# Row statistics kept beside the rows, and band matrices loaded as interleaved strips

**Trace summary.** How to read it: one execution, slowest core, us unless ns; L and a number is a source line. 1 busy time by engine, 2 the same in 40 slices (tenths; PEclk the granted TensorE clock), 3 DMA queues, 4 the chain that set the end, 5 groups by cost and what they waited for, 6 DMA issues and landing times. The chain is left out here.

```text
span 9536.2 us, 227064 instructions
## 1 busy us (share of the span) xinstructions
PE 7608.3 (80%) x63295; PEld 6796.0 (71%) x63295; DVE 7432.4 (78%) x22922; ACT 5111.4 (54%) x14354; POOL 6520.8 (68%) x8672
## 2 busy tenths in 40 slices
PE   4999999989899999989457587877877888367676
PEld 3888888888888888888446466666666666256444
DVE  4999999989898898989714689989989989615322
ACT  2666666678888888888400155445445445300122
POOL 2777777767777777777421698888888889322443
PEclk9999999999999999999756799999999999756666
DMA  5222222223333333333133699899898898232899
GB/s 214 75 75 71 75 75 71 75 77 105 100 105 99 103 103 104 102 103 105 44 85 90 236 325 310 306 322 313 305 319 313 306 321 306 96 91 83 346 400 384
DMA packets 1039338, 1701.80 MB, mean 178 GB/s; under 512 B 224241, under 2 KB 554609, under 8 KB 1001329
## 3 DMA queue, kind: packets, MB, share of 16 engines
q1 hardware_dynamic: 906864, 1232.71, 39.5%
q10 hardware_dynamic: 82432, 308.59, 8.8%
q0 software_dynamic: 49152, 151.04, 4.1%
HBM read 1238.83 MB, written 452.04 MB: 177 GB/s over the span
## 5 line engine op out<-in xcount | busy, mean ns | idle before, releaser
L1686 PE MATMUL ps_conv<-cv_parts,cv_band 128*128 128x127 f16 (+1 forms) x12288 | 1519.8, 228 | 311.5 <-DMA cv_band<-bands 191.4
L1686 PE MATMUL ps_conv<-cv_signs,cv_band 128*128 128x127 f16 (+1 forms) x12288 | 1516.0, 227 | 5.5 <-issue 5.5
L1686 PEld LDWEIGHTS ps_conv<-cv_parts,cv_band 128*128 128x128 bf16 x12288 | 1002.1, 102 | 513.1 <-issue 221.7
L1686 PEld LDWEIGHTS ps_conv<-cv_signs,cv_band 128*128 128x128 f16 x12288 | 998.8, 102 | 6.1 <-issue 6.1
L845 PE MATMUL ps_queries<-ctx,qa_qt 128*128 (+1 forms) x4096 | 834.5, 349 | 191.9 <-ACT qa_qt L900 113.1
L1820 DVE SCALAR_TENSOR_TENSOR cv_x<-ps_conv,unscale,cv_x 128x128 f32<-128x128 f32 x2048 | 836.1, 478 | 174.0 <-PE ps_conv L1686 153.9
L1735 ACT ACTIVATE cv_parts<-cv_norm 128x512 f16<-128x512 f32 x512 | 322.8, 631 | 1181.8 <-POOL cv_norm L1938 1174.7
L845 PEld LDWEIGHTS ps_queries<-ctx,qa_qt 128*128 128x128 f32 x4096 | 683.4, 196 | 296.6 <-issue 137.5
L1936 POOL TENSOR_TENSOR cv_norm<-cv_x,cv_mean 128x512 f32<-128x512 f32 x512 | 790.5, 1544 | 98.2 <-DVE cv_parts L1874 80.6
L886 ACT ACTIVATE qa_qp<-qa_qb,qa_bias,qa_sc 128x128 f32<-128x128 f32 x2048 | 841.9, 491 | 9.2 <-POOL qa_bias L980 9.2
L248 PE MATMUL ps_keys<-wk,ka_x 128*128 128x192 f32 x4096 | 841.8, 328 | 0.0
(11 more groups left out here) (286 smaller groups left out, 21246.5 us busy)
## 6 DMA issues: line engine op xcount, KB each, us to landing
cv_band<-bands SPq DMA_DIRECT2D x1024, 594.0 KB, 6.0
ka_x<-in_x SPq DMA_DIRECT2D x128, 1024.0 KB, 4.8
qa_x<-in_x SPq DMA_DIRECT2D x128, 1024.0 KB, 5.1
x_rows<-qa_x SPq DMA_DIRECT2D x512, 256.0 KB, 2.3
cv_x<-x_rows ACTq DMA_DIRECT2D x256, 512.0 KB, 6.3
x_rows<-cv_x ACTq DMA_DIRECT2D x256, 512.0 KB, 6.8
tc_x<-x_rows SPq DMA_DIRECT2D x512, 256.0 KB, 9.0
out<-tc_o POOLq DMA_DIRECT2D x512, 256.0 KB, 6.2
```

The costliest lines, as they stand in the source:

```text
L1686: last = nc.tensor.matmul(out[:, to], weights.bitcast(BF16) if kind == 0 else weights, moving, start=dy == 1 and step == 0, stop=dy == 2 a ...
```

**Starting point.**

| what | us |
|---|---|
| time before, median of 3 (lowest, highest) | 9526.78 (9522.05, 9535.74) |
| the profiled execution, and its span | 9537.82, 9536.2 |
| keys and queries | about 150 to 4520 of the span |
| first expert block | about 4520 to 5300 |
| convolution | about 5300 to 8150 |
| second expert block, transposition | about 8150 to 9536 |
| in 5300 to 8150: 24,528 recorded band matmuls, busy | 3337.8 for the sum of their groups |
| in 5300 to 8150: transposes and gate matmuls of PE, busy | 288.6 and 478.6 |

**Reference program.**

```python
# layer 0: kernelised attention over normalised channels, then an expert block over tokens
x = x + _L0_conv_ref(_ln_c(x), w1, b1, w2, b2, wa, ba, proj)
t = _to_tokens(x)                       # (16, 16384, 128)
t = t + _L0_ffn_ref(_ln_t(t), gate_w, gate_b, weight1, weight2)
x = _from_tokens(t, x)
# layer 1: two depthwise 3x3 convolutions, then an expert block
xn = _ln_c(x)                           # eps 1e-6, over the channels of a point
x = x + dwconv(ste_sign(xn), weight) + dwconv(xn, ste_sign(weight))
t = _to_tokens(x)
t = t + _L1_ffn_ref(_ln_t(t), ...)      # eps 1e-5, over the channels of a token
x = _from_tokens(t, x)

def _ffn_ref(x, ...):                   # 64 experts pick 8 tokens of each image
    probs = softmax(x @ gate_w.T + gate_b, axis=tokens)
    vals, idx = top_k(probs, 8)
    pooled = sum of the 8 gathered rows, weighted by vals
    out = gelu(pooled @ weight1) @ weight2
    return zeros.at[idx].add(out * vals)
```

**Patch.** The queries store each row of x1 as 130 floats: two statistics (twice the mean, and the variance with the epsilon of the tokens' norm) ahead of the 128 values. The first expert block gathers and writes 130 floats too, and computes the two statistics of the rows that it changes. The convolution reads them with the image; the statistics and deviations of its own are gone, and the reciprocal roots are made by 3 Newton steps on VectorE (13 dependent operations of 64 columns, twice an image) where GpSimd raised to a power. The 18 band matrices of a unit are interleaved (element by element) in SBUF, so that a row holds only 34 nonzero-bearing steps of 18 values for a block of 32 rows: four DMAs of 32 x 1224 bytes load a unit, the rest of the buffer stays zero, and a matmul reads its weights with a step of 18 elements. The table in device memory has 64 records of 20,480 elements where it had 128 of 152,576; it is filled once, ahead of the keys, and the 128 DMAs during the keys are gone.

```diff
-                        write_band(sp, k, i * LAP + s)
...
-def row_deviation(nc, pool, g, k, i, s):
+def row_deviation(nc, pool, g, k, i, s, rows):
 
     gp = nc.gpsimd
     until(pool, g.stats, i, s + 1)
@@ -626,6 +626,7 @@
 
     def done(m):
         until(pool, g.dev, i, 8 * s + m)
+    gp.tensor_tensor(rows[:, :, 0], bn[:, :, 1], bn[:, :, 4], ALU.add)
...
-    gp.tensor_tensor(w[:, 1, :], w[:, 0, :], w[:, 3, :], ALU.add).then_inc(g.dev.sem, 1)
+    gp.tensor_tensor(rows[:, :, 1], w[:, 0, :], w[:, 3, :], ALU.add).then_inc(g.dev.sem, 1)
     done(6)
-    gp.tensor_tensor(g.rs[:, s % 2, :], w[:, 1, :], k.neg_half[:, 0:4], ALU.pow).then_inc(g.dev.sem, 1)
+    gp.tensor_tensor(g.rs[:, s % 2, :], rows[:, :, 1], k.neg_half[:, 0:4], ALU.pow).then_inc(g.dev.sem, 1)
...
-                    if live(RO):
-                        i2, s2 = at(i, s, RO)
-                        until(sp, rows, i, 2 * (s - RO) + 2)
+                    if live(RO + ST):
+                        i2, s2 = at(i, s, RO + ST)
+                        until(sp, rows, i, 2 * (s - RO - ST) + 2)
+                        settle(sp)
+                        until(sp, g.rn.dev, i, 8 * (s - RO - ST) + 6)
                         settle(sp)
                         sp.dma_start(sink[bass.ds(i2 // 2, 1), bass.ds(i2 % 2, 1), s2, :, :, :]
-                                     .rearrange("b j x y d -> (b j x) y d"), x1[:, s2 % 8, :, 0:C]).then_inc(stored[s2 % 8], 16)
+                                     .rearrange("b j x y d -> (b j x) y d"), x1[:, s2 % 8, :, 0:R1]).then_inc(stored[s2 % 8], 16)
...
-                        g = G[:, 4 * b:4 * b + 4, :].rearrange("p q d -> p (q d)")
-                        v.tensor_tensor(g, ps[:, 2 + b % 2, :], g, ALU.add).then_inc(added, 1)
+                        g = G[:, 4 * b:4 * b + 4, wide_row]
+                        made = v.tensor_tensor(g, ps[:, 2 + b % 2, :].rearrange("p (q d) -> p q d", q=4), g, ALU.add)
+                        made.then_inc(added if layer else rowed, 1)
+                        if layer == 0:
+                            dve.wait_ge(rowed, 4 * b + 1)
+                            for q in range(4):
+                                last = v.bn_stats(bn[:, 4 * b + q, :], G[:, 4 * b + q, wide_row])
+                            last.then_inc(rowed, 1)
+                            dve.wait_ge(rowed, 4 * b + 2)
+                            s4 = bn[:, 4 * b:4 * b + 4, :]
+                            w4 = w[:, 0:3, 4 * b:4 * b + 4]
+                            v.tensor_tensor(G[:, 4 * b:4 * b + 4, 0], s4[:, :, 1], s4[:, :, 4], ALU.add)
+                            v.tensor_tensor(w4[:, 0, :], s4[:, :, 1], s4[:, :, 4], ALU.subtract)
+                            v.scalar_tensor_tensor(w4[:, 1, :], s4[:, :, 2], 1e-5 * C, s4[:, :, 5], ALU.add, ALU.add).then_inc(rowed, 1)
+                            dve.wait_ge(rowed, 4 * b + 3)
+                            v.scalar_tensor_tensor(w4[:, 2, :], w4[:, 0, :], 0.25, w4[:, 0, :], ALU.mult, ALU.mult).then_inc(rowed, 1)
+                            dve.wait_ge(rowed, 4 * b + 4)
+                            v.scalar_tensor_tensor(G[:, 4 * b:4 * b + 4, 1], w4[:, 1, :], 1.0 / C, w4[:, 2, :], ALU.mult, ALU.add) \
+                                .then_inc(added, 1)
...
-BAND = W + 4
-RECORD = 152576
 UNITS = C // 2
-FILLS = 32
+MATS = 2 * TAPS
+BLOCK = 32
+STRIP = (BLOCK + 2) * MATS
+RECORD = 20480
+FILLS = 8
...
-                act.wait_ge(k.zeroed, 16 * FILLS)
...
-                sp.dma_start(k.tap_rows, table[:, :, :, :].rearrange("c k y d -> c (k y d)")).then_inc(spread, 16)
+                sp.dma_start(tap_rows, table[:, :, :, :].rearrange("c d k y -> c (d k y)")).then_inc(spread, 16)
                 sp.wait_ge(spread, 16)
-                sp.dma_start(k.wrow[:, :], k.tap_rows.rearrange("c n -> (c n)").rearrange("(a n) -> a n", a=1)
-                             .broadcast_to([128, C * 27])).then_inc(spread, 16)
-                sp.wait_ge(spread, 32)
-
-
-def write_band(sp, k, c):
-
-    at = k.bands[bass.ds(c, 1), 1:1 + 128 * (TAPS * BAND + 1)].rearrange("a (x r) -> (a x) r", r=TAPS * BAND + 1)
-    sp.dma_start(at[:, 0:TAPS * BAND].rearrange("x (m q) -> x m q", q=BAND)[:, :, 0:3],
-                 k.wrow[:, :].rearrange("x (c n) -> x c n", c=C)[:, bass.ds(c, 1), :].rearrange("x a (m d) -> x (a m) d", d=3),
-                 allow_slow_non_contiguous=True).then_inc(k.banded, 16)
+                for h in range(2):
+                    sp.dma_start(unit_rows.rearrange("u (d h m) -> u d h m", d=3, h=2)[:, :, h, :],
+                                 tap_rows.rearrange("(u h) (d m) -> u h d m", h=2, d=3)[:, h, :, :],
+                                 allow_slow_non_contiguous=True).then_inc(spread, 16)
+                sp.wait_ge(spread, 48)
+                sp.wait_ge(zeroed, 16 * FILLS)
+                shifted = k.bands[:, 0:BLOCK * (STRIP + MATS)].rearrange("u (r e) -> r u e", r=BLOCK)
+                sp.dma_start(shifted[:, :, 0:3 * MATS], unit_rows.rearrange("(a u) e -> a u e", a=1)
+                             .broadcast_to([BLOCK, UNITS, 3 * MATS]), allow_slow_non_contiguous=True).then_inc(k.banded, 16)
...
-        X = sb("cv_x", [128, 2, 128, C])
+        X = sb("cv_x", [128, 2, 128, R1])
...
-        band = sb("cv_band", [128, 4, 2, TAPS * BAND], F16)
+        band = sb("cv_band", [128, 4, W + 2, MATS], F16)
...
                 def load_band(i, unit):
                     until(sp, conv, i, unit + 1 - 4)
                     settle(sp)
-                    sp.dma_start(band[:, unit % 4, :, :], k.bands[2 * unit:2 * unit + 2, 0:128 * TAPS * BAND]
-                                 .rearrange("c (x r) -> x c r", r=TAPS * BAND)).then_inc(band_in[unit % 4], 16)
+                    for block in range(128 // BLOCK):
+                        rows, first = slice(BLOCK * block, BLOCK * block + BLOCK), BLOCK * block
+                        sp.dma_start(band[rows, unit % 4, first:first + BLOCK + 2, :].rearrange("r q m -> r (q m)"),
+                                     k.bands[unit, 0:BLOCK * STRIP].rearrange("(r e) -> r e", r=BLOCK)).then_inc(band_in[unit % 4], 16)
...
-                                    m = 3 * kind + dy
-                                    weights = band[:, unit % 4, n, BAND * m + 2:BAND * m + 2 + W]
+                                    weights = band[:, unit % 4, 1:1 + W, TAPS * n + 3 * kind + dy]
...
-                    def statistics2(pair):
-                        dve.wait_ge(x_in[pair], (i + 2) * 16)
-                        for y in range(8):
-                            last = v.bn_stats(bn2[:, 8 * (pair % 4) + y, :], X[:, 1 - par, 8 * pair + y, :])
-                        last.then_inc(stats2.sem, 1)
-
-                    def deviation2(batch):
-                        rows = slice(32 * batch, 32 * batch + 32)
-                        m = mean[:, 1 - par, rows]
-                        until(dve, stats2, i + 1, 4 * batch + 4)
-                        v.tensor_tensor(m, bn2[:, :, 1], bn2[:, :, 4], ALU.add).then_inc(dev2.sem, 1)
-                        v.tensor_tensor(w2[:, 0, :], bn2[:, :, 1], bn2[:, :, 4], ALU.subtract).then_inc(dev2.sem, 1)
-                        v.scalar_tensor_tensor(w2[:, 1, :], bn2[:, :, 2], 1e-6 * C, bn2[:, :, 5], ALU.add, ALU.add) \
-                            .then_inc(dev2.sem, 1)
-                        until(dve, dev2, i + 1, 6 * batch + 2)
-                        v.tensor_scalar(m, m, 0.5, None, ALU.mult).then_inc(dev2.sem, 1)
-                        v.scalar_tensor_tensor(w2[:, 2, :], w2[:, 0, :], 0.25, w2[:, 0, :], ALU.mult, ALU.mult) \
-                            .then_inc(dev2.sem, 1)
-                        until(dve, dev2, i + 1, 6 * batch + 5)
-                        until(dve, pow2, i + 1, batch)
-                        v.scalar_tensor_tensor(v2[:, :], w2[:, 1, :], 1.0 / C, w2[:, 2, :], ALU.mult, ALU.add) \
-                            .then_inc(dev2.sem, 1)
+                    def roots2(half):
+                        rows, q = slice(64 * half, 64 * half + 64), 1 - par
+                        n = ROOT_STEPS * half
+
+                        def done(made):
+                            nonlocal n
+                            n += 1
+                            made.then_inc(root2.sem, 1)
+                            until(dve, root2, i + 1, n)
+
+                        for pair in range(8 * half, 8 * half + 8):
+                            dve.wait_ge(x_in[pair], (i + 2) * 16)
+                        m, y = mean[:, q, rows], rs2[:, q, rows]
+                        v.tensor_scalar(m, X[:, q, rows, 0], 0.5, None, ALU.mult)
+                        done(v.tensor_scalar(v2[:, :], X[:, q, rows, 1], 9e-6, None, ALU.subtract))
+                        done(v.tensor_scalar(bits[:, :], v2[:, :].bitcast(U32), 1, None, ALU.logical_shift_right))
+                        done(v.tensor_copy(guess[:, :], bits[:, :]))
```

(82 more changed lines are left out.)

24 lines of the change are left out of this document (11 added, 13 removed).

**After the run.** Faster: a run takes 1.7% less time than it did.

The changed kernel took 9362.22 us (median of four runs, 9353.80 to 9370.65) beside 9530.6 us of the kernel before on the same chip: a ratio of 0.9825, 95% interval [0.9813, 0.9837], or 168 us less. The profiled execution has a span of 9357.0 us where the one before had 9536.2.

What follows compares the result with a forecast made beforehand. The prediction put the start, the convolution (no engine alone the limit, three relieved) and added statistics work on the path that sets the end: 9527 - 100 - 350 + 50 = 9127, predicted as 9130 us, range 8960 to 9900.

Steps and rivals of the forecast that it cites:

- The start: First 150 us, before the key pass: 39 MB of band-table zeros become 2.6 MB, taking 100 us off.
- The convolution, the step that failed: Convolution, 2850 us in two windows: relieving three engines makes it about 2430 us, 420 less, of which 350 are counted.
- the 88%: Convolution: VectorE and GpSimd, at 2100 to 2150 us of work, stay busy for the 88% reached before, giving about 2430 us.
- the price of the Newton steps: Convolution: 32 Newton chains of 14 short operations add an estimated 100 us of VectorE work.
- the bands as a relief: Convolution: band strips of 157 KB a unit instead of 594 end the 190 us that PE waited for bands.
- The other side: Convolution: strided weight loads double the 55 ns matmul pitch, stage 3470 us, kernel about 10,090 us; chance a quarter.
- The small terms: First expert stage: statistics on VectorE add some 40 us; the queries' store: an extra GpSimd operation adds perhaps 10 us.

**Why the prediction was right in its direction and too high in its size.**

**The main cause of the measured outcome**, 168 us less, is that the convolution no longer computes row statistics on VectorE. With the statistics part of the change alone (statistics stored with the rows, Newton steps, old bands) the kernel took 9370.75 us beside 9532.84 before it, ratio 0.9834 [0.9813, 0.9856], against 0.9825 [0.9813, 0.9837] for the whole change; the convolution went from 2805 to 2643 us. With the band part alone the ratio was 0.9980 [0.9971, 0.9990]. With the new bands in both, the convolution took 2866 us with the old statistics and roots and 2720 with stored statistics and the roots still raised to a power on GpSimd. Newton steps in place of that power took off another 20 us by the traces, to 2701, so it is the statistics and not the roots that pay. The start gains 78 us more, of which the bands take 58 back in the convolution.

**The start.** The forecast took 100 us off for the 39 MB of zeros that become 2.6. The traces show 78 us: the first context matmul of the keys begins at 91 us where it began at 169. That was right in mechanism and a little large. (The 157 KB that the forecast gave a unit's strips are 153 in the unit in which the old bands were 594; nothing in its sum hangs on it.)

**The convolution, the step that failed.** The forecast put VectorE and GpSimd at 2100 to 2150 us of work each and let them again be busy for the 88% of the stage that they reached before. That gave about 2430 us, 420 less, and the forecast took 350 of them. The stage became 105 us shorter. GpSimd's work came out as forecast, 2159 us; VectorE's was 2241, and it was busy 83% of 2701 us. As an estimate from these figures, 2241 us at 88% are some 2547, so of the 271 us between 2430 and 2701 VectorE's larger work makes 117 and the lower share 154; the forecast had kept 70 in hand. Three terms were wrong: the price of the Newton steps, the bands as a relief, and the 88%.

The first is the price of the Newton steps. 32 chains of short operations were taken at 100 us of VectorE. They took 224 us, the sum of their groups, because an operation of 0.23 us lasts up to 1.5 us when it runs beside a 512-column operation of GpSimd. They also stand in VectorE's order ahead of the part that GpSimd waits for, in waits of up to 7.4 us. With the chain replaced by one operation that writes a constant, the kernel took 9237.05 us, 125 less than the changed kernel, and its convolution 2586 us, 115 less. That is the price of the whole chain, of which the forecast had counted 100 us of VectorE's work; how it divides between duration and place in the order no run shows. The Trainium skill, page "SBUF — State Buffer", section "Who interferes with whom", says that a VectorE instruction with two SBUF inputs contends with a GpSimd instruction that reads SBUF; the trace agrees for the Newton steps, with 1.46 us beside a GpSimd operation and 0.23 us without one. The chain's operations with one input were stretched too (1.49 us for 0.20), which that sentence does not cover. The kernel before had a sign of it: one of its small operations, of 128x16, took 188 ns in the median and up to 1190.

The second is the bands, counted as a relief: PE waited 190 us for them before, and this was to end. It still waited 131 us, and in the convolution the bands cost time: 61 us when they were the only change, 58 us on top of the statistics. The transfers had not held the stage. With the old loads of 594 KB a unit and the statistics stored, the stage ran 162 us shorter at 333 GB/s and 96% of DMA busy. Part of the price is the weights' step of 36 bytes: a weight load took 149 ns for 102 and a matmul 62 ns for 55, and with neighbouring elements read instead the kernel took 9328.50 us, and the stage lost 28 us. With one DMA a unit instead of four, the kernel took 9352.41 us, 10 us less, with overlapping intervals, and the stage 12 less. So some 30 us of the bands' 58 stay without a shown cause; the four issues may hold 12 of them. The two were not taken out together.

The third, and the largest by the estimate above, is the 88%. The stage of the changed kernel is 2701 us with VectorE busy 83% and GpSimd 80% of it. It is not the bands: with the old bands and the stored statistics the two were at 84% and 81%. It is not the roots alone: without the chain VectorE was at 79% and GpSimd at 84%. With the roots back on GpSimd, GpSimd reached 91%. So the share was read as a constant and is none, and taking work off both engines did not return it in proportion. TensorE, to which the forecast gave no part in this sum, is now the busiest engine, 86% of the stage where it was 80%; but with neighbouring weights it worked 108 us less and the stage lost only 28, so it does not hold the stage alone. That the engines hand chunks to one another in a fixed order with few buffers, so that one engine's bursts are the other's waits, would explain it; no run isolated this, and the cause stays open.

Without the whole chain and without the bands' price the stage would be, as an estimate that adds the two runs, 2643 - 115 = 2528 us, 277 below before. The forecast of 350 had the chain in it at 100 us, so at least 73 us of the 245 that were missing stay with the share.

**The other side.** The forecast gave a quarter to weight loads that double the matmul's pitch to 110 ns, for a kernel of about 10,090 us. The pitch did grow, but by 7 ns and not 55. The Trainium skill, page "SBUF — State Buffer", section "Door 1: The DMA port swizzle", says that an access that moves to a new 16-byte line pays a penalty; the traces agree that the step of 36 bytes has one, 47 ns on a load of 128 elements.

**The small terms.** The first expert block was forecast 40 us longer for its statistics and is 17 longer in the changed kernel (15 with the statistics alone, 2 with the bands alone); the queries were forecast 10 us longer for the extra GpSimd operation, and they are, with the keys, 11 shorter, for which no run shows a cause.

**What to carry to other kernels.**

Price a chain of short VectorE operations by what such operations take beside GpSimd (here about 0.2 us alone, up to 1.5 beside a 512-column operation), look for the longest of them in the trace before as well as the mean, and ask what stands behind the chain in that engine's order. Here a transfer share of 90% was not the limit; putting one part of a change in alone told so. The busy share that the engines reach before a change is not what they must reach after it: here the busier of VectorE and GpSimd was at 83 to 91%. Work that was moved from one engine of a coupled pair to the other gained 20 us, and work that moved to earlier stages gained 146 in the convolution and cost the first expert block some 15.

**What the runs showed of the hardware that was not expected.**

- 128 weights of 16 bits read with a step of 36 bytes load in 149 ns, where neighbouring ones take 101 to 102; the pitch of 128-column matmuls at the full granted clock rises from 55 to 62 ns.
- VectorE operations of 128x64 lasted up to 1.5 us beside a 512-column operation of GpSimd and ended with it, with one input as with two; alone, and beside GpSimd's power of 16 columns, they took 0.20 to 0.23 us.
- The transfers of the convolution ran at 313 GB/s with 90% of DMA busy in the kernel before, and at 333 GB/s with 96% when VectorE and GpSimd had less work.
- Raising 128x64 elements to a power on GpSimd took 10.55 us, and the chain of 14 VectorE operations in its place 7 us on average (224 us over 32; two of the 14 stay with the power), while the stage differed by 20 us.
